# A graph network kernel: LayerNorm variances and roots of four tiles at a time, spread to all partitions by DMA, with whole centering

**Profiler page.** How to read it: one execution, slowest core, us unless ns; L and a number is a source line. 1 busy time by engine, 2 the same in 40 slices (tenths; PEclk the granted TensorE clock), 3 DMA queues, 4 the chain that set the end, 5 groups by cost and what they waited for, 6 DMA issues and landing times. The chain is left out here.

```text
span 5999.5 us, 69266 instructions
## 1 busy us (share of the span) xinstructions
PE 5746.8 (96%) x18244; PEld 3026.1 (50%) x18244; DVE 5014.9 (84%) x7726; ACT 4085.9 (68%) x6953; POOL 3979.7 (66%) x3021
## 2 busy tenths in 40 slices
PE   5899998899999999999999999999999899999997
PEld 3345554455555555555555455455554455555553
DVE  5989987788888888898888888888898788887774
ACT  3786788567667667676676676676766645547885
POOL 6778877883865848838648568388388887161854
PEclk8999999999999999999999999999999999999998
DMA  6622210321321232222223124123133543122332
GB/s 67 56 56 60 52 36 2 66 40 26 61 45 29 43 62 30 39 61 37 37 49 47 32 37 64 30 36 62 31 53 70 97 69 67 48 78 78 104 103 56
DMA packets 269643, 317.36 MB, mean 53 GB/s; under 512 B 133428, under 2 KB 149867, under 8 KB 269268
## 3 DMA queue, kind: packets, MB, share of 16 engines
q0 software_dynamic: 137600, 85.68, 14.4%
q1 hardware_dynamic: 131668, 227.25, 13.9%
HBM read 201.32 MB, written 109.30 MB: 52 GB/s over the span
## 5 line engine op out<-in xcount | busy, mean ns | idle before, releaser
L796 POOL DMA_INDIRECT ring<-message_sums,owner x2000 | 2674.5, 1337 | 1242.4 <-issue 598.8
L986 ACT ACTIVATE work<-bank,eps 128x500 f32<-128x500 f32 x1775 | 1192.7, 672 | 930.7 <-PE bank L940 763.4
L940 PE MATMUL bank<-work,mean 128*128 128x500 f32 x3550 | 1758.5, 587 | 31.4 <-ACT work L961 24.8
L905 PE MATMUL bank<-work,w_all 128*128 128x500 f32 x2500 | 1242.3, 588 | 28.6 <-DVE work L1051 6.6
L922 PE MATMUL bank<-picked,rel 128*128 128x500 f32 x2500 | 1136.9, 584 | 4.8 <-DVE scanned L1013 1.5
L988 ACT ACTIVATE work<-work 128x500 f32<-128x500 f32 x1775 | 1101.3, 620 | 56.6
L1002 DVE SCALAR_TENSOR_TENSOR picked<-kind,source 128x500 f32<-128x500 uint8 x1650 | 1031.7, 672 | 85.7 <-PE bank L922 76.6
L1088 DVE SCALAR_TENSOR_TENSOR work<-bank,vec,work 128x500 f32<-128x500 f32 x1250 | 907.7, 731 | 196.9 <-PE bank L905 106.5
L933 PE MATMUL bank<-high,center_r 128*128 128x500 f32 x1348 | 933.1, 692 | 21.7 <-DVE low L1059 19.0
L969 ACT ACTIVATE high<-work,vec 128x500 fp32r<-128x500 f32 x961 | 670.9, 704 | 394.1 <-PE bank L934 315.1
L940 PEld LDWEIGHTS bank<-work,mean 128*128 128x128 f32 x3550 | 635.0, 190 | 531.3 <-issue 385.6
(11 more groups left out here) (105 smaller groups left out, 5874.2 us busy)
## 6 DMA issues: line engine op xcount, KB each, us to landing
message_sums<-sums SPq DMA_DIRECT2D x275, 250.0 KB
agg_rows<-message_sums SPq DMA_DIRECT2D x220, 250.0 KB
ring<-message_sums,owner POOLq DMA_INDIRECT x2000, 3.9
rows<-in_x SPq DMA_DIRECT2D x100, 250.0 KB
out<-rows SPq DMA_DIRECT2D x100, 250.0 KB
rows<-message_sums SPq DMA_DIRECT2D x55, 250.0 KB
stage<-in_edge_type SPq DMA_DIRECT2D x100, 125.0 KB, 4.7
source_rows<-source SPq DMA_DIRECT2D x25, 250.0 KB, 2.2
```

The costliest lines, as they stand in the source:

```text
L796: pool.indirect_dma_start(dest[:, c * D:(c + 1) * D], None, a, bass.IndirectOffsetOnAxis(ap=index[:, at:at + 1], axis=0)).then_inc(done, 16)
L905: last = pe.matmul(dest[:, 0:COLS], weight(st), st.x, start=True, stop=agg is None, skip_group_check=True)
L940: pe.matmul(product_bank("v", st)[:, 0:COLS], mean[:, :], sq_buf[st.n % SQUARES], start=True, stop=True).then_inc(s["v"], 1)
L986: act.activation(rstd, product_bank("v", st)[:, 0:COLS], ACT.Ln, bias=eps[:, 0:1]).then_inc(s["ln"], 1)
```

**Timings so far.**

| What | Before |
|---|---|
| time, median of 3 runs | 5986.93 us (5985.79 to 5987.37) |
| the profiled execution: time, span | 6001.25 us, 5999.5 us |
| TensorE matmuls busy | 5746.8 us (96%) |
| VectorE busy | 5014.9 us (84%) |
| ScalarE busy | 4085.9 us (68%) |
| GpSimd busy | 3979.7 us (66%) |
| mean granted TensorE clock | 0.986 |
| DMA moved | 317.36 MB, 53 GB/s |

**Task.**

```
N, E, D, L, R = 100000, 25000, 64, 10, 5
def layer(x, params):                       # ten times, over 100000 nodes of 64 features
    Wr, Wo, b, g, be = params
    h = einsum('nd,rdk->rnk', x, Wr)
    agg = segment_sum(h[edge_type, src], dst, N)
    y = relu(agg + x @ Wo + b) + x
    mu = mean(y); var = mean((y - mu) ** 2)
    return (y - mu) * rsqrt(var + 1e-5) * g + be
x = layernorm(x + ten_layers(x))
x = layernorm(x + segment_sum((x @ W1[type])[src], dst))   # 16 relations
```

**Modification.** Centering is always one whole f32 matmul. ScalarE copies the centered values from PSUM to SBUF and squares them. When four tiles' squares are there (or six microseconds of the scheduler's time have passed), four f32 matmuls with 32 columns of weights go to four column parts of the array and to four groups of 32 partitions of one bank; in each, 16 partitions hold the variance of one half of a tile. One Ln and one Exp serve the four tiles. SyncE then issues one DMA per tile, from SBUF to SBUF, that reads two partitions of the roots 64 times each and writes 128 partitions into the tile's buffer of squares. VectorE multiplies from SBUF. Only sources get their offset, now on ScalarE. The ring of gathered tiles is 5 instead of 6, the buffers of squares 11 instead of 3; the scheduler prefers the sources' chain.

```diff
 
 LANES = 10
 TARGET_LANES = 9
-RING = 6
+RING = 5
 PICKS = 5
 STAGES = 3
 AGGS = 5
-SQUARES, ROOTS, HALVED = 3, 2, 2
-MORE_ON_PE = 0.0
+SQUARES, ROOTS, HALVED = 11, 2, 1
+GROUP, PATIENCE = 4, 6.0
+MORE_ON_PE = -1e9
 LATER = 0.0
+AHEAD = 20.0
 BANKS, FOR_ROOTS = 8, 2
 AT_MOST = {"p": 3, "q": 4, "v": 2, "mm": 1}
 
 LOAD, LAYER, SKIP, LAST, ADD, OUT = "load", "layer", "skip", "last", "add", "out"
...
+    def next_group(self):
+
+        waiting = self.queue["v"][:GROUP]
+        if not waiting:
+            return []
+        ready = waiting[-1][0]
+        if len(waiting) < GROUP:
+            ready = max(ready, waiting[0][0] + PATIENCE)
+        group = Step(MEANS, ("group", len(self.groups)))
+        group.members = [st for _, st in waiting]
+        return [(ready, group)]
+
     def want_agg(self, st, now):
...
-                    pool.memset(mean[part, part], 1.0 / D).then_inc(s["picked"], 1)
+                    pool.memset(mean[part, 16 * half:16 * half + 16], 1.0 / D).then_inc(s["picked"], 1)
                 pool.wait_ge(s["picked"], 3)
                 for a, v in ((ident[:, :], 1.0), (center[:, :], 1.0 - 1.0 / D)):
...
+                def spread(st):
+
+                    sp.wait_ge(s["rstd"], st.group.v + 1)
+                    roots = root_buf[st.group.v % ROOTS]
+                    two_rows = bass.AP(roots[:, :].tensor, 32 * st.place * COLS, [[16 * COLS, 2], [0, 64], [1, COLS]])
+                    sp.dma_start(sq_buf[st.n % SQUARES], two_rows).then_inc(s[f"spread{st.n % SQUARES}"], 16)
+
...
-                def variance(st):
-                    pe.wait_ge(s["square"], st.n + 1)
-                    bank_used(pe, "v", st)
-                    pe.matmul(product_bank("v", st)[:, 0:COLS], mean[:, :], sq_buf[st.n % SQUARES], start=True,
-                              stop=True).then_inc(s["v"], 1)
+                def variances(group):
+
+                    pe.wait_ge(s["square"], group.members[-1].n + 1)
+                    bank_used(pe, "v", group)
+                    for st in group.members:
+                        at = 32 * st.place
+                        last = pe.matmul(product_bank("v", group)[at:at + 32, 0:COLS], mean[:, :],
+                                         sq_buf[st.n % SQUARES], start=True, stop=True, tile_position=(0, at))
+                    last.then_inc(s["v"], 1)
 
                 k = 0
...
                     act.wait_ge(s["q"], st.n + 1)
                     if st.n >= SQUARES:
-                        act.wait_ge(s["v"], st.n - SQUARES + 1)
+                        act.wait_ge(s["z"], st.n - SQUARES + 1)
+                    if whole:
+                        act.activation(st.x, product_bank("q", st)[:, 0:COLS], ACT.Identity, bias=left_out(st))
+                    else:
+                        act.activation(st.x, product_bank("q", st)[:, 0:COLS], ACT.Copy)
                     act.activation(sq_buf[st.n % SQUARES], product_bank("q", st)[:, 0:COLS], ACT.Square,
-                                   bias=left_out(st) if st.kind == LAYER and st.h is None else 0.0
+                                   bias=left_out(st) if whole else 0.0
                                    ).then_inc(s["square"], 1)
 
                 def upper_half(st):
                         act.wait_ge(s[f"store{st.g % 2}"], 16 * (st.g // 2))
                     act.activation(sums[st.g % 2][:, 0:end], product_bank("p", st)[0:P, 0:end], ACT.Copy).then_inc(s["sums"], 1)
 
-                def inverse_root(st):
-                    n, rstd = st.n, rstd_buf[st.n % ROOTS]
-                    act.wait_ge(s["v"], n + 1)
-                    if n >= ROOTS:
-                        act.wait_ge(s["z"], n - ROOTS + 1)
-                    act.activation(rstd, product_bank("v", st)[:, 0:COLS], ACT.Ln, bias=eps[:, 0:1]).then_inc(s["ln"], 1)
-                    act.wait_ge(s["ln"], n + 1)
-                    act.activation(rstd, rstd, ACT.Exp, scale=-0.5).then_inc(s["rstd"], 1)
-
-                parts = {"square": square, "high": upper_half, "evac": keep_sums, "rstd": inverse_root}
+                def inverse_roots(group):
+
+                    v, used = group.v, 32 * len(group.members)
+                    roots = root_buf[v % ROOTS][0:used, :]
+                    act.wait_ge(s["v"], v + 1)
+                    if v >= ROOTS:
+                        act.wait_ge(s["z"], plan.groups[v - ROOTS].members[-1].n + 1)
+                    act.activation(roots, product_bank("v", group)[0:used, 0:COLS], ACT.Ln, bias=eps[0:used, 0:1]
+                                   ).then_inc(s["ln"], 1)
+                    act.wait_ge(s["ln"], v + 1)
+                    act.activation(roots, roots, ACT.Exp, scale=-0.5).then_inc(s["rstd"], 1)
+
+                def norm(st):
+                    act.wait_ge(s["z"], st.n + 1)
+                    act.activation(st.x, st.x, ACT.Identity, bias=vec[:, st.layer, 3:4]).then_inc(s["norm"], 1)
...
-                    centered, rstd = product_bank("q", st)[:, 0:COLS], rstd_buf[st.n % ROOTS]
-                    dve.wait_ge(s["rstd"], st.n + 1)
-                    if st.kind == LAYER and st.h is None:
-                        done = dve.scalar_tensor_tensor(out=st.x, in0=centered, scalar=left_out(st), in1=rstd,
-                                                        op0=ALU.add, op1=ALU.mult)
-                    elif st.kind == LAYER:
-                        done = dve.scalar_tensor_tensor(out=st.x, in0=centered, scalar=vec[:, st.layer, 2:3], in1=rstd,
-                                                        op0=ALU.mult, op1=ALU.mult)
+                    slot_of = st.n % SQUARES
+                    dve.wait_ge(s[f"spread{slot_of}"], 16 * (st.n // SQUARES + 1))
+                    if st.kind == LAYER:
+                        done = dve.scalar_tensor_tensor(out=st.x, in0=st.x, scalar=vec[:, st.layer, 2:3],
+                                                        in1=sq_buf[slot_of], op0=ALU.mult, op1=ALU.mult)
                     else:
-                        done = dve.tensor_tensor(st.x, centered, rstd, ALU.mult)
+                        done = dve.tensor_tensor(st.x, st.x, sq_buf[slot_of], ALU.mult)
                     done.then_inc(s["z"], 1)
 
```

More of the change, by code:

```diff
@@ L43 @@
 LOAD, LAYER, SKIP, LAST, ADD, OUT = "load", "layer", "skip", "last", "add", "out"
-SUM, TURN, GOES, KIND = "sum", "turn", "goes", "kind"
+SUM, TURN, GOES, KIND, MEANS = "sum", "turn", "goes", "kind", "means"
 class Step:
@@ L52, in __init__ @@
         self.p = self.f = self.n = self.h = self.l = self.a = self.g = self.k = self.use = None
+        self.group = self.place = self.v = None
         self.rows = self.agg = self.other = self.before = self.after = None
@@ L56, in of @@
         return self.tile[0] == what
-FIFO = {"mm", "v", "square", "rstd", "evac", "first", "low", "z", "norm", "pick", "scan", "add", "unstage", "join",
+FIFO = {"mm", "v", "square", "rstd", "spread", "evac", "first", "low", "z", "norm", "pick", "scan", "add", "unstage", "join",
         "put", "get", "gather", "fetch_stage", "fetch_other", "store_sums", "fetch_relations"}
 ENGINE = {"p": "PE", "mm": "PE", "q": "PE", "v": "PE", "high": "ACT", "square": "ACT", "rstd": "ACT", "evac": "ACT",
-          "first": "DVE", "low": "DVE", "z": "DVE", "norm": "DVE", "pick": "DVE", "scan": "DVE", "add": "DVE",
+          "first": "DVE", "low": "DVE", "z": "DVE", "norm": "ACT", "pick": "DVE", "scan": "DVE", "add": "DVE",
           "unstage": "DVE", "join": "DVE", "put": "POOL", "get": "POOL", "gather": "POOL", "gather_target": "POOL",
           "scatter": "POOL", "fetch_rows": "SP", "fetch_stage": "SP", "fetch_agg": "SP", "fetch_other": "SP",
-          "fetch_relations": "SP", "save": "SP", "store_sums": "SP", "store_rows": "SP"}
-COST = {"mm": 0.84, "v": 0.84, "high": 0.58, "square": 0.57, "rstd": 1.34, "evac": 0.58, "first": 0.67, "low": 0.65,
-        "z": 0.67, "norm": 0.48, "pick": 0.64, "scan": 1.22, "add": 0.65, "unstage": 0.9, "join": 0.3, "put": 12.2,
+          "fetch_relations": "SP", "save": "SP", "store_sums": "SP", "store_rows": "SP", "spread": "SP"}
+COST = {"mm": 0.84, "v": 0.9, "high": 0.58, "square": 1.14, "rstd": 1.34, "evac": 0.58, "first": 0.67, "low": 0.65,
+        "z": 0.67, "norm": 0.62, "pick": 0.64, "scan": 1.22, "add": 0.65, "unstage": 0.9, "join": 0.3, "put": 12.2,
         "get": 12.2, "gather": 12.8, "gather_target": 12.2, "scatter": 12.2}
-HOLDS = {"first": "p", "evac": "p", "join": "p", "z": "q", "rstd": "v", "scan": "mm"}
-SEEN, LANDED, GATHERED = 0.2, 7.0, 6.0
+HOLDS = {"first": "p", "evac": "p", "join": "p", "square": "q", "rstd": "v", "scan": "mm"}
+SEEN, LANDED, GATHERED, SPREAD = 0.2, 7.0, 6.0, 5.0
 class Plan:
@@ L84, in __init__ @@
         self.next_sum, self.nodes_stored, self.slot_free = 0, [], {}
-        self.held = []
+        self.held, self.groups = [], []
         self.bank_free, self.holder, self.holds = [0.0] * BANKS, [None] * BANKS, dict.fromkeys(AT_MOST, 0)
@@ L120, in ring @@
         if kind == "square":
```

(69 more changed lines are left out.)

**Estimate beforehand.** TensorE, 96% busy, bounded the old kernel; compute alone would end near 5400 us. On-chip transfers on two engines, 11.5 ms or about 8.8 ms, plus part of 1.7 ms other traffic, gave about 10900 us, range 8800 to 12900.

**After the run.** Change in run time: +102.5%.

| What | Before | After |
|---|---|---|
| time, median of 4 runs | 5986.36 us (5984.83 to 5987.37) | 12117.85 us (12103.18 to 12139.67) |
| ratio | | 2.0246, 95% interval 2.0211 to 2.0281 |
| profiled execution: time, span | 6001.25 us, 5999.5 us | 12109.94 us, 12108.1 us |
| TensorE, VectorE, ScalarE busy | 5746.8, 5014.9, 4085.9 us | 6926.3, 3979.3, 3054.1 us |
| mean granted TensorE clock | 0.986 | 0.743 |

The kernel takes twice as long. The page of after: busy times, the 40 slices, the DMA queues that answer to the earlier trace rows, and the chain that ended last, by engine and by line.

What follows compares the result with a forecast made beforehand.

Steps and rivals of the forecast that it cites:

- The main cause: SyncE's on-chip transfers: a two-piece pattern is carried by two DMA engines while fourteen idle, 8.8 to 11.5 ms on both.
- The price of a packet: SyncE queue: 101 ns a packet from the old rows, perhaps 75 to 80 ns for packets staying on the chip.
- The total: Whole kernel: about 10900 us, range 8800 to 12900, compute engines mostly idle behind the on-chip transfers.
- what comes on top of the 9.3 ms: DMA engines: part of the other traffic, 28.3% of the old span or 1.7 ms an engine, adds to the on-chip transfers.
- What the compute was worth without the transfer: Compute engines: with variance savings, whole centering and longer waits, compute alone would end near 5400 us.
- 1040 us saved on variances: TensorE: four variance products side by side save up to 1319 us of records, about 1040 us after scaling by overlap.
- 320 us given back by whole centering: TensorE: whole product 1018 ns, halved one at least twice 389 ns, so 1348 of them add some 320 us.
- some waits: Compute: longer waits for the group of tiles and for the on-chip transfer, no separate size given.
- the sign: Whole kernel: slower, with chances of 0.78 for slower, 0.2 for faster and 0.02 for the same.
- The rival: On-chip transfers: rows dealt over all 16 engines, 1.4 ms each, kernel near 5400 us; chance of faster 0.2.

**Why the prediction was right, and where it missed.**

**The main cause.** Each of the 1775 on-chip transfers reads a pattern whose outermost dimension is two, so two DMA engines move its 128 rows of 2000 bytes, 64 each, at 82 ns a row: 5.2 us a transfer, 1775 x 64 x 82 ns = 9.3 ms on each of the two. The trace has exactly two packets of that queue in progress for 8024 of 12108 us, and VectorE multiplying every 5.2 us with gaps of 4.5. With 128 different input rows from DRAM in place of the roots, in a pattern of two pieces with a gap between them, the kernel took 11928 us; with the same rows end to end, which 16 engines share, 6482 us. With the whole computation kept and the roots read from 32 partitions four times each, it took 6311 us instead of 12118. The prediction put this first, and it is what happened. The Trainium skill, "DMA: Bandwidth & Descriptors", section on why a DMA increments its semaphore by 16, states that the count of engines is the largest up to 16 that divides the outermost dimension of both sides; by that rule two, four and 32 source partitions, and 125 rows, give two, four, sixteen and five engines, and the counts of packets in progress agree. The trace of before had shown it already, with five packets in progress for 1136 us.

**The price of a packet.** It was put between 75 and 101 ns, with 101 from the mean of the old queue. The median packet of 2000 or 2048 bytes already took 82 or 84 ns before the change; after it the 2000-byte ones took 82 in the median and 89 in the mean. The forecast's 75 to 80 ns, for packets that stay on the chip, had no row behind it; rows from DRAM took 82 ns in the median too. With half the bytes in each, a packet took 46 ns and the kernel 8169 us, so it is the bytes that are paid, at 36 ns for 1000, with some 10 ns on top.

**The total.** 10900 us was forecast and 12118 measured, inside the range of 8800 to 12900. The term that was too small was what comes on top of the 9.3 ms: it was put at 1.7 ms an engine or less, as a mean over 16. But the 750 transfers of 125 rows use five engines, and the two are among them: for 831 us three packets of these transfers ran beside two of the on-chip ones. All packets of 125 rows took 9.3 ms together, 1.9 ms on each of five. Shared evenly, the 137600 packets of the gathers and scatters, 11.0 ms together, are 0.7 ms on each of 16. And the on-chip packets are some 9.6 ms on each of two instead of 9.3: all packets of 2000 bytes took 21.5 ms, of which 2.3 ms are taken off for other transfers, as before the change. By this estimate each of the two engines has some 12.2 ms of work in a span of 12.1, where packets of two queues may overlap; no run varied the other traffic alone. SyncE's queue itself was not always full: fewer than two of its packets were in progress for 967 us. SyncE, in its fixed order, waited for the next roots, though often while earlier spreads were still running:

```profile
SPq L812 <- ACT root L1037: 2319.1, 434, 21.3
```

**What the compute was worth without the transfer.** The prediction had 5400 us for it, from 1040 us saved on variances, 320 us given back by whole centering, and some waits. With the transfers left out, the kernel took 5932 us against 5997: this step failed, though it did not decide the sign (one run, which has the shorter ring and the scheduler's new preference too). The single matmuls show the sizes: four variances side by side take 0.98 us instead of 3.36, which saves 960 us and not 1040, close (the groups of before add up to 7390 us and not 7280, which alone makes it 1026); but a halved centering takes 0.46 us and not 0.78, so that whole centering gives back 512 us and not 320. The 389 ns of a half's record, twice, was taken for its price, while records overlap; the distance between the starts of neighbours is the price. TensorE lost another 218 us to idleness. So even with free transfers the kernel gains 1.1%, and real ones, at 3.9 us to landing with 128 different source partitions, cost more than that (6165 us).

**The rival.** The forecast's way to a faster kernel was that all 16 engines share a spread, 1.4 ms each, ending near 5400 us. That failed twice over: the engines were two, and, with the transfer cut into two of 64 rows that 16 engines share, the kernel still took 11204 us, as up to sixteen of them read the same partition at once: where all did, a packet took 1080 ns instead of 82, one row each 68 ns, whatever the number of engines. No kernel here with such transfers beat the one before.

**What to carry to other kernels.**

Before a transfer goes on the path, read its pattern from outside in: in every run here its outermost dimension told how many engines carried it, once pieces that lie end to end are counted as one, and a broadcast should come from many copies, not many readings of one. Here the matmul had already left 16 copies of every root, and reading all of them was worth 5807 us of 12118. A low mean DMA share says nothing against a full queue: look at the rhythm of the waits and at how many packets are in progress. And price a matmul by the distance to its neighbour, not by its record.

**What the runs showed that was not expected.**

- One partition of SBUF is a limit of its own. With 16 engines sharing 64 readings of one partition, a packet took 493 ns in the mean instead of 89, and 1080 ns where all sixteen read the same one: a row of 2000 bytes each 68 ns, or some 29 GB/s. The Trainium skill, "SBUF — State Buffer", section on the DMA port swizzle, states that DMA bandwidth depends on how many of SBUF's 16 ports the partitions reach; the order of the runs agrees (one partition at a time 11204 us, 32 partitions 6311, 128 partitions 6165). No run here parts a partition from its port.
- Two pieces that lie end to end in DRAM are dealt out as one dimension of 128, and a gap of sixteen rows between them halves the kernel's speed: 6482 against 11928 us.
- A slower kernel makes its own matmuls slower. With gaps of up to 15 us between bursts the mean granted clock fell from 0.986 to 0.743, and TensorE was busy 6926.3 us for work that took 5459.4 us with the on-chip transfers left out.
